# An attention layer on one core: batch statistics aggregated in two parts, and the first token tile's operands made separately

**Trace summary.** One profiled execution on the slowest core, in us unless ns is written; L12 is line 12 of the kernel. 1 busy time (PEld: TensorE's weight loads), 2 busy tenths in 40 slices (PEclk: granted clock), 3 DMA queues, 4 the chain that ended last, 5 costly groups with the idle time before them and its releaser, 6 DMA issues.

```text
span 893.8 us, 14470 instructions
## 1 busy us (share of the span) xinstructions
PE 826.1 (92%) x3818; PEld 677.5 (76%) x3818; DVE 797.9 (89%) x956; ACT 710.0 (79%) x1037; POOL 690.5 (77%) x327
## 2 busy tenths in 40 slices
PE   1087999999999999999999999999999899999995
PEld 1065888888888888888888888888888787878883
DVE  5789999999999999999999999999999888989981
ACT  4568888888888888888888888898888788888871
POOL 0016888898888888898888888888888878878884
PEclk9999999999999999999999999999999999999998
DMA  9908889998989999998899988988899887989784
GB/s 367 396 1 201 198 231 229 231 231 229 226 233 229 236 228 230 232 231 233 222 230 230 236 217 229 239 227 217 233 223 236 222 209 205 223 217 233 204 226 129
DMA packets 80671, 201.17 MB, mean 225 GB/s; under 512 B 27365, under 2 KB 27882, under 8 KB 80618
## 3 DMA queue, kind: packets, MB, share of 16 engines
q1 hardware_dynamic: 43968, 132.17, 52.5%
q10 hardware_dynamic: 36650, 68.45, 33.1%
HBM read 48.50 MB, written 17.83 MB: 74 GB/s over the span
## 4 chain that ended last, share of the span: by engine, by line
PE 39%; DMA 18%; DVE 14%; issue 11%; ACT 9%; ACTq 7%; SPq 1%; DVEq 1%
PE value_sums L763 17%; DMA pt_low<-turned 15%; DVE neg_max L587 7%; PE scores L739 6%; PE scores L740 6%; PE scores L741 5%; ACTq L453 5%; DMA turned<-in_x 4%; ACT probs L481 3%; PE projected L722 3%; DVE turned L599 3%; ACT pt_high L445 2%; DVE value_sums L618 2%; ACT y_high L430 1%; DVE x_in L624 1%
## 5 line engine op out<-in xcount | busy, mean ns | idle before, releaser
L326 POOL TENSOR_TENSOR pt_low<-pt_low,pt_high 128x1024 fp32r<-128x1024 f32 x256 | 614.3, 2407 | 130.3 <-ACT pt_high L445 130.0
L445 ACT CAST pt_high<-pt_low 128x1024 fp32r<-128x1024 f32 x256 | 267.9, 1046 | 105.2 <-DMA pt_low<-turned 91.0
L587 DVE TENSOR_REDUCE neg_max<-scores 128x1 f32<-128x1024 f32 x256 | 309.3, 1208 | 21.5 <-PE scores L741 21.2
L599 DVE STREAM_TRANSPOSE turned<-probs 128x1024 f32<-128x1024 f32 x256 | 313.6, 1225 | 2.8 <-ACT probs L481 1.9
L481 ACT ACTIVATE probs<-scores,neg_max 128x1024 f32<-128x1024 f32 x256 | 285.5, 1115 | 37.0 <-DVE neg_max L587 34.1
L739 PE MATMUL scores<-u_high,y_high 128*128 128x512 f32 x512 | 209.3, 409 | 11.0 <-ACT probs L481 9.7
L740 PE MATMUL scores<-u_low,y_high 128*128 128x512 f32 x512 | 200.6, 392 | 0.0
L741 PE MATMUL scores<-u_high,y_low 128*128 128x512 f32 x512 | 200.4, 391 | 0.0
L763 PE MATMUL value_sums<-pt_high,v_high 128*128 128x512 f32 x512 | 139.3, 395 | 9.6 <-ACT pt_high L445 7.1
L763 PE MATMUL value_sums<-pt_high,v_low 128*128 128x512 f32 x512 | 137.9, 392 | 0.0
L763 PE MATMUL value_sums<-pt_low,v_high 128*128 128x512 f32 x512 | 136.4, 389 | 0.0
(11 more groups left out here) (73 smaller groups left out, 520.8 us busy)
## 6 DMA issues: line engine op xcount, KB each, us to landing
pt_low<-turned SPq DMA_DIRECT2D x640, 128.0 KB, 3.8
pt_low<-turned ACTq DMA_DIRECT2D x384, 128.0 KB, 3.9
x_in<-in_x SPq DMA_DIRECT2D x32, 512.0 KB, 6.0
inv_rows<-inverses ACTq DMA_DIRECT2D x64, 256.0 KB, 3.5
out_dram<-x_in SPq DMA_DIRECT2D x32, 512.0 KB, 4.0
turned<-in_x SPq DMA_DIRECT2D x28, 512.0 KB, 7.6
inverses<-inv_blocks ACTq DMA_DIRECT2D x64, 16.0 KB
w_in<-in_w_kqv ACTq DMA_DIRECT2D x1, 192.0 KB
```

Of the source, the lines that this page charges most:

```text
L326: nc.gpsimd.tensor_tensor(slab(pt_low[:, slot, a]), raw_slab(slot, a), slab(pt_high[:, buf, a]).bitcast(F32), ALU.subtract).then_inc(pt_lo ...
L445: nc.scalar.copy(pt_high[:, buf, a].rearrange("p m i -> p (m i)"), raw_slab(slot, a)).then_inc(pt_high_ready, 1)
L587: nc.vector.tensor_reduce(neg_max[:, j % SMALL:j % SMALL + 1], scores[j % 2][:, :], axis=AX.X, op=ALU.max, negate=True).then_inc(max_ready, 1)
L599: nc.vector.transpose(turned[:, buf, :, :, t, :].rearrange("p q m i -> p m q i"), probs[:, j % PROBS, :].rearrange("p (m q j) -> p m q j", ...
```

**Old kernel.**

| what | before |
|---|---|
| median time (three runs, 893.82 to 896.46) | 895.69 us |
| time of the profiled execution | 895.68 us |
| span of its profile | 893.8 us |
| busy: PE, DVE, ACT, POOL | 826.1, 797.9, 710.0, 690.5 us |
| loads for the statistics: DMA rate from 20 to 40 us | 410 GB/s |
| 45 to 51 us: busy PE, DVE, ACT | 5.78, 4.43, 4.16 us |
| 51 to 58 us: busy PE, DVE, ACT | 4.96, 5.21, 2.28 us |
| 64 to 76 us: busy PE, DVE, ACT | 8.54, 12.00, 8.37 us |
| 200 to 850 us: busy PE, DVE, ACT, POOL | 643.45, 604.62, 542.70, 548.00 us |

**Reference program.**

```python
mean = jnp.mean(x, axis=(0, 2, 3), keepdims=True)
var = jnp.var(x, axis=(0, 2, 3), keepdims=True)
t = (x - mean) * jax.lax.rsqrt(var + EPS)
t = t * gamma[None, :, None, None] + beta[None, :, None, None]
t = t.reshape(B, C, H * W).transpose(0, 2, 1)
kqv = t @ W_kqv.T + b_kqv
q, k, v = jnp.split(kqv, 3, axis=-1)
s = jnp.einsum('bnc,bmc->bnm', q, k) / scale
attn = jax.nn.softmax(s, axis=-1)
o = jnp.einsum('bnm,bmc->bnc', attn, v)
o = o @ W_proj.T + b_proj
o = o.transpose(0, 2, 1).reshape(B, C, H, W)
return o + x
```

**Modification.** The statistics of the first 29 batches in order of work (22 of DVE's, 7 of ACT's) are aggregated by themselves before DVE's last two batches; the result is written back as one more (count, mean, sum of squares) triple, and the last `bn_aggr` takes that triple and the last three batches. For the first batch, the first 128 columns of u's high and low parts and of Y are made on their own, in a bank of `value_sums`; the other 384 columns of the first half of Y follow, and the second half of Y is made inside tiles 1 and 2, as for other batches. The score products of tile 0 wait for each half of u's low part by itself. The matmuls on the identity are 12, and wait for ACT's last mean.

```diff
-WARM_UP = 14
+WARM_UP = 12
+LATE_DVE, LATE_ACT = 2, 1
+EARLY_DVE, EARLY_ACT = DVE_BATCHES - LATE_DVE, ACT_BATCHES - LATE_ACT
+EARLY_BATCHES = EARLY_DVE + EARLY_ACT
...
                 for k in ACT_SLOTS:
                     batch_moments(rnd, k)
-            nc.scalar.mul(batch_stats[:, :, 1:2], neg_means.rearrange("p (b one) -> p b one", one=1), -1.0,
+                    if rnd == STAT_ROUNDS - 1 and k == ACT_SLOTS[0]:
+                        nc.scalar.mul(batch_stats[:, 0:EARLY_ACT, 1:2],
+                                      neg_means[:, 0:EARLY_ACT].rearrange("p (b one) -> p b one", one=1), -1.0,
+                                      ).then_inc(early_ready, 1)
+            nc.scalar.mul(batch_stats[:, EARLY_ACT + 1, 1:2], neg_means[:, EARLY_ACT:EARLY_ACT + 1], -1.0,
                           ).then_inc(act_stats_ready, 1)
...
-            for h in range(BANKS):
-                s = slice(h * BANK, (h + 1) * BANK)
-                nc.scalar.activation(by_slab(u_high[:, 0, s]), by_tile(x_in[:, s]), ACT.Identity, bias=offset,
-                                     scale=gain).then_inc(first_high, 1)
...
+            first_high_part(0, slice(0, 1))
+            first_high_part(0, slice(1, GROUP))
+            act.wait_ge(first_proj, 1)
+            first_y_high(slice(0, P), value_sums[0][:, 0:P], first_y_high_ready)
+            first_high_part(1, slice(0, GROUP))
+            act.wait_ge(proj_ready, 1)
+            first_y_high(slice(P, BANK), projected[0][:, P:BANK], proj_high)
...
+            def aggregate_early():
+
+                dve.wait_ge(stat_in_used, STAT_ROUNDS * len(DVE_SLOTS) - LATE_DVE)
+                dve.wait_ge(counts_set, 3)
+                dve.wait_ge(early_ready, 1)
+                linked(nc.vector.bn_aggr(early_moments[:, :], stats[:, 0:early_end]))
+                nc.vector.tensor_scalar(early_triple[:, 1:2], early_moments[:, 0:1], 1.0, None, ALU.mult)
+                nc.vector.tensor_scalar(early_triple[:, 2:3], early_moments[:, 1:2], float(EARLY_BATCHES * TOKENS), None,
+                                        ALU.mult).then_inc(bn_step, 1)
+                chain[0] += 1
...
-            linked(nc.vector.bn_aggr(moments[:, :], stats[:, :]))
+            linked(nc.vector.bn_aggr(moments[:, :], stats[:, early_end:]))
...
+            first_u_part(0, slice(0, 1))
+            first_u_part(0, slice(1, GROUP))
+            first_low_part(1, slice(0, P), first_low)
+            first_u_part(1, slice(0, GROUP))
+            first_low_part(2, slice(P, BANK), u_low_ready)
+            dve.wait_ge(first_y_high_ready, 1)
+            first_y_low(slice(0, P), value_sums[0][:, 0:P], first_y_low_ready)
+            first_low_part(3, slice(BANK, TOKENS), u_low_ready)
+            dve.wait_ge(proj_high, 1)
+            first_y_low(slice(P, BANK), projected[0][:, P:BANK], proj_low)
...
-            pe.wait_ge(act_stats_ready, 1)
+            pe.wait_ge(neg_mean_ready, ACT_BATCHES)
             for _ in range(WARM_UP):
                 nc.tensor.matmul(scores[0][:, 0:P], ident[:, :], ident[:, :], start=True, stop=True)
...
+                if first and j == 0:
+                    pe.wait_ge(first_y_low_ready, 1)
+                elif r % GROUP == 0 or (first and j == 1):
 
                     pe.wait_ge(proj_low, nth_chunk(batch, (Y0, Y1)[r // GROUP]) + 1)
-                if r == 0:
-                    pe.wait_ge(u_low_ready, batch * BANKS + BANKS)
                 for h in range(BANKS):
+                    if r == 0:
+                        pe.wait_ge(u_low_ready, batch * BANKS + h + 1)
...
-                if r in OWN_PROJECT and not (first and j == 1):
+                if r in OWN_PROJECT:
                     project(pair * 2 + parity, OWN_PROJECT[r], parity)
...
-            for k in range(BANKS):
-                project(0, k, 0)
+            pe.wait_ge(first_low, 1)
+            first_project(slice(0, P), value_sums[0][:, 0:P], first_proj)
+            pe.wait_ge(u_low_ready, 1)
+            first_project(slice(P, BANK), projected[0][:, P:BANK], proj_ready)
```

More of the change, by code:

```diff
@@ L115, in attention_program @@
         out_bias = sb("out_bias", [P, 1])
-        stats = sb("stats", [P, DVE_BATCHES * BANKS * SIX + ACT_BATCHES * THREE])
-        batch_stats = stats[:, DVE_BATCHES * BANKS * SIX:].rearrange("p (b three) -> p b three", three=THREE)
+        stats = sb("stats", [P, DVE_BATCHES * BANKS * SIX + (ACT_BATCHES + 1) * THREE])
+        triples_at = EARLY_DVE * BANKS * SIX
+        early_end = triples_at + EARLY_ACT * THREE
+        late_dve_at = triples_at + (ACT_BATCHES + 1) * THREE
+        batch_stats = stats[:, triples_at:late_dve_at].rearrange("p (b three) -> p b three", three=THREE)
+        early_triple = batch_stats[:, EARLY_ACT, :]
+        early_moments = sb("early_moments", [P, 2])
         neg_means = sb("neg_means", [P, ACT_BATCHES])
@@ L161, in attention_program @@
         act_stats_ready = sem("act_stats_ready")
+        early_ready = sem("early_ready")
         bn_step = sem("bn_step")
@@ L169, in attention_program @@
         first_high = sem("first_high")
+        first_low = sem("first_low")
+        first_proj = sem("first_proj")
+        first_y_high_ready = sem("first_y_high_ready")
+        first_y_low_ready = sem("first_y_low_ready")
         u_ready = sem("u_ready")
@@ L313, in _ @@
             nc.gpsimd.memset(inv_cols[:, :], 0.0).then_inc(inv_zeroed, 1)
-            nc.gpsimd.memset(batch_stats[:, :, 0:1], float(TOKENS)).then_inc(counts_set, 1)
+            nc.gpsimd.memset(batch_stats[:, 0:EARLY_ACT, 0:1], float(TOKENS)).then_inc(counts_set, 1)
+            nc.gpsimd.memset(batch_stats[:, EARLY_ACT:EARLY_ACT + 1, 0:1], float(EARLY_BATCHES * TOKENS)).then_inc(counts_set, 1)
+            nc.gpsimd.memset(batch_stats[:, EARLY_ACT + 1:, 0:1], float(TOKENS)).then_inc(counts_set, 1)
             def u_low_part(batch, buf, half):
@@ L367, in batch_moments @@
                 nc.scalar.activation(probs[:, 1, :], stat_in[:, k, :], ACT.Square, bias=neg_means[:, b:b + 1], scale=1.0,
-                                     accum_out=batch_stats[:, b, 2:3]).then_inc(act_stat_in_used, 1)
+                                     accum_out=batch_stats[:, b + b // EARLY_ACT, 2:3]).then_inc(act_stat_in_used, 1)
             for k in ACT_SLOTS:
@@ L405, in _, with first_high_part, first_y_high @@
             act.wait_ge(x_ready[0], 16)
-            for h in range(BANKS):
-                s = slice(h * BANK, (h + 1) * BANK)
-                nc.scalar.activation(by_slab(u_high[:, 0, s]), by_tile(x_in[:, s]), ACT.Identity, bias=offset,
-                                     scale=gain).then_inc(first_high, 1)
+            def first_high_part(half, tiles):
+                s = slice(half * BANK, (half + 1) * BANK)
+                nc.scalar.activation(by_slab(u_high[:, 0, s])[:, tiles], by_tile(x_in[:, s])[:, tiles], ACT.Identity,
+                                     bias=offset, scale=gain).then_inc(first_high, 1)
+            def first_y_high(columns, bank, ready):
+                done = nc.scalar.activation(y_high[:, 0, columns], bank, ACT.Identity, bias=y_bias[:, :], scale=1.0)
+                done.then_inc(ready, 1)
+            first_high_part(0, slice(0, 1))
[5 more added lines that the diff above has]
+            first_y_high(slice(P, BANK), projected[0][:, P:BANK], proj_high)
             def centre(pair, parity, h):
@@ L482, in exponentials, with step @@
                                      scale=1.0, accum_out=row_sum[:, s:s + 1]).then_inc(exp_ready, 1)
-            def step(pair, phase, j, first=False, last=False):
+            def step(pair, phase, j, last=False):
                 batch, parity, r = pair * 2, j // TILES, j % TILES
@@ L499, in step @@
                     return
-                if r in OWN_HIGH and not (first and j == 2):
+                if r in OWN_HIGH:
                     proj_high_part(batch + parity, OWN_HIGH[r], parity)
@@ L510, in step @@
                     centre(*((pair, 1) if parity == 0 else (pair + 1, 0)), CENTRE_STEPS.index(r))
-            for k in range(BANKS):
-                proj_high_part(0, k, 0)
             for j in range(PAIR):
-                step(0, 0, j, first=True)
+                step(0, 0, j)
             with nc.Fori(1, 1 + LOOP_PAIRS, RING, engines=(mybir.EngineType.Activation,), hint_back_edge=True) as pair:
@@ L531, in half_moments, with linked @@
                 for h in range(BANKS):
-                    at = (b * BANKS + h) * SIX
+                    at = (b * BANKS + h) * SIX + (late_dve_at - triples_at if b >= EARLY_DVE else 0)
                     taken = nc.vector.bn_stats(stats[:, at:at + SIX], rows[:, h * BANK:(h + 1) * BANK])
                 return taken
+            chain = [0]
+            def linked(instruction):
+                chain[0] += 1
+                instruction.then_inc(bn_step, 1)
+                dve.wait_ge(bn_step, chain[0])
+            def aggregate_early():
[6 more added lines that the diff above has]
```

(46 more changed lines are left out.)

**Effect.** Faster: a run takes 1.3% less time than it did.

The kernel after takes 884.34 us, median of six runs (882.88 to 887.15), beside 895.84 us for the kernel before (six runs, 893.82 to 898.48). The ratio is 0.9874, 95% interval 0.9854 to 0.9893: 11.5 us faster, where 1.7 us were forecast. The profiled execution took 882.88 us, with a span of 881.0 us.

A forecast was written before the change was run, and what follows sets the result against it. The prediction took a serial chain to bound the first 70 us and TensorE, nearly always busy, the rest. Gains of 0.7 and 1.75 us less 0.75 made 1.7 us: 895.7 to 894.0 us, range 891.8 to 896.4.

The forecast's parts named there:

- The step that failed: Behind the first 70 us: TensorE busy 643.45 of 650 us, so an earlier start should reach the end nearly whole.
- Statistics: End of the statistics chain: final aggregation falls from 1.56 to 0.3 us, last two batches delayed 0.6 us; net gain 0.7 us.
- First tile: Start of tile 0: scores begin about 2.9 us after u's first high part instead of 4.65; gain 1.75 us.
- What comes back: Tiles 1 and 2: Y's second half moves there, its low part costing 0.75 us on VectorE, busy from 64 to 76 us.
- The forecast sum: Whole kernel: 0.7 + 1.75 - 0.75 = 1.7 us gained, 895.7 becoming about 894.0 us.
- statistics delay: VectorE's last two statistics batches: early aggregation and small operations do not fit its idle 1.26 us, delaying them some 0.6 us.

**Why the prediction was wrong, and what the gain was.**

**Main cause.** The kernel became faster because the change enlarges one tensor of the statistics and adds another, and so shifts all later tensors by 64 bytes per partition. An unused tensor of 64 bytes in the kernel before, with no other edit, gave 884.76 us against 896.44 us (ratio 0.9876), the whole gain; the complete change with the old addresses gave 896.73 us (ratio 1.0004), nothing. The path, as the traces show it: the slab transfers land some 0.5 us sooner after their group's last transpose (slab 1 of a batch's first group: 11.43 us before, 10.85 us with the unused tensor alone; its two transfers from ScalarE's queue are issued at the same point and take 5.56 instead of 6.05 us), ScalarE's exponential for the next tile is no longer late, and TensorE stops waiting for it (8.6 us of such waits in 530 us before, 0.6 us with the unused tensor). A batch takes 25.02 instead of 25.33 us. Why the transfers take less time at the new addresses stays open.

**The step that failed: that TensorE is busy 643.45 of 650 us behind the start, so that an earlier start of the first tiles reaches the end nearly whole and nothing else changes there.** With this step the forecast put all that lies behind the start at nothing; of the 12.8 us by which the span is shorter, 12.0 came behind the start of batch 4. The busy time seemed to say that TensorE sets the pace from 84 us on. It did not: the loop was paced by a ring of transpose, slab transfer, cast, exponential and scores. Matmuls overlap in the records (389 ns each, the next one starting after 227 ns), so waits of 0.4 us mostly hide between them, and 99.8% busy stood beside 1.2% fewer matmuls than the engine ran in the kernel after (2,470 against 2,501 in 530 us). The profile before held the signs: TensorE was only 39% of the chain that ended last, with DMA at 18%, and the weight loads of the scores waited 25.2 us in all for the exponential. In such a loop slabs that land 0.5 us sooner went with 0.3 us less in each of 22 batches, and a head start is not sure to survive: with the whole change at the old addresses it was 1.86 us at batch 4, and at batch 26 the kernel was 1.7 us behind the one before (708.60 against 706.88 us). At the new addresses, where TensorE is 87% of the chain that ended last, a head start did reach the end: the kernel with the statistics part alone was 1.28 us ahead of the one with the unused tensor alone at batch 4, and 1.64 us ahead at the last row maximum.

**No step asked what the edit moves in memory.** The forecast summed instructions and waits and took the rest as unchanged. The diff shows both declarations, stats with three more floats and early_moments, ahead of x_in. That this mattered could not be read from the profile before; that it was possible could be.

**Statistics, forecast 0.7 us: right in sum, with one term off and some luck.** The last aggregation took 0.29 us for 30 values (0.3 forecast), the early one 1.44 us (1.4), and u's first high part began 0.72 us sooner. But the small operations behind the early aggregation held the last two batches up by 0.17 us, not 0.4. The aggregation so delayed them by 0.38 us; they began 0.63 us later (0.6 forecast) because the batches ahead of them had also ended 0.25 us later, at 42.63 instead of 42.38 us, behind later loads. With the statistics part alone, at the new addresses, the batches ahead ended as before, the last two began 0.38 us later, and u's first high part began 0.96 us sooner. That kernel took 882.55 us, 2.2 us under the kernel with the unused tensor alone, more than the 0.7 us: in its trace u's first low part also began 0.90 us after its high part, where it took 1.37 us before (49.62 to 50.99 us). It led by 1.28 us at batch 4, by 1.64 us at the last row maximum and by 2.0 us at the end of the span; why the lead grows is not shown.

**First tile, forecast 1.75 us for the scores' start: the mechanism is right, the size depends on the clock.** From u's first high part to the scores it took 2.50 us with the whole change at the old addresses (2.9 forecast, 4.65 before), because the products ahead of the scores took 0.6 us and not 1.0, and 3.01 us in the profiled execution of the change itself. There the granted clock was 0.50 of full from 50.6 to 54.0 us, half of 2.4 GHz, so 1.2 GHz; the 24 passes on the identity had ended at 48.4 us and TensorE had stood idle for 1.5 us. The same instructions kept 1.00 in the trace of the change at the old addresses, where the passes ended at 48.2 us and the idle time was 1.55 us. One trace each doesn't say how often it falls. A scores' start is also not yet a row maximum: at the old addresses the scores came 2.99 us sooner and the first row maximum 2.72 us, because the second half of the products waited 0.54 us for u's second low part.

**What comes back, forecast 0.75 us: right, mechanism and size.** Y's second low part took 0.71 us, and VectorE did it between the third and the fourth row maximum. With the change at the old addresses the first three row maxima came 2.72 us sooner and the fourth 2.08 us sooner: 0.64 us given back. It was 0.63 us in the change itself (1.49 to 0.86 us) and 0.64 us with the first tile's part alone; with the statistics part alone nothing was given back there. It fell at 60 us, ahead of the stretch from 64 us on that the forecast had named.

At the new addresses the first tile's part does not pay: 884.34 us with both parts against 882.55 us with the statistics alone, each from its own round. The clock's fall (1.2 us at the first row maximum between the two traces with the whole change) and the 0.64 us are the likeliest reasons in the profiled run; as the cause of the medians' difference they are argued, not shown.

**The forecast sum** of 1.7 us is near the lead at batch 4 with the old addresses (1.86 us), with a statistics delay put too long and a first tile put too slow. It was no forecast of the end, because what lies between is not bound by TensorE at those addresses.

**Batches 26 to 31** gave 4.6 us in the change's trace. Of these, 2.2 us lie in batch 26, where the loop ends and its unrolled copy begins: TensorE waited there for nothing that the profile shows, 2.58 us before and 2.02 us after, and before the clock then fell to half for 3.4 us (from 708.9 us on), after it did not. Of the eleven traces seven have a fall of 3.4 us between 707 and 743 us. The four without it are the three with all tensors 64 bytes higher (the change, its statistics part, the unused tensor alone) and the one with only pt_low higher. It doesn't simply go with the faster loop: with an unused tensor of 32 bytes most batches took 25.0 us, and the clock fell at 707.6 us. With one trace each a cause isn't shown.

**What to carry to other kernels.**

An edit that changes a tensor's size moves all that is allocated behind it, and here 64 bytes were worth 1.2%, more than six times the 1.7 us forecast from the order of work. Before a gain or a loss of about a per cent is put down to the order of work, run the old kernel with the new addresses, and the new one with the old addresses. And where an engine seems to be busy all the time, count its instructions per stretch and look at the chain that ended last: a share of busy near 100% doesn't say that the engine sets the pace.

**What the runs showed of the hardware.**

- The same slab transfers into pt_low land later or sooner by where the tensors lie, all moved together: slab 1 of a batch's first group lands 11.43 us after its group's last transpose with pt_low 32 bytes past a multiple of 256, 11.37 at 0, 11.17 at 64, 10.85 at 96, and 11.42 again 256 bytes on from the first (one trace each). With the destination alone moved to 96 it was 11.18 us, in a slower loop.
- Value-sum matmuls of 512 columns took 389 ns in the records with all tensors moved together and 394 to 395 ns (start to start 232 instead of 227 ns) where turned, pt_high and pt_low alone lay 64 bytes higher. Score matmuls, whose operands had not moved, were slower there too (231 to 235 instead of 227 ns). A batch took 25.41 instead of 25.02 us, with hardly a wait of TensorE's on record.
- The granted clock fell to half, for 3.4 us, where TensorE came back from a short idle time: at 50.6 us in the change's trace (idle for 1.5 us, and again for 0.4 us), at 708.9 us in the trace before (idle for 2.58 us). It stayed at full speed after 1.55 us idle with the same instructions, and after 2.02 us in the change's trace at 700.3 us.
